# Later reads of PE's list results on VectorE, and gathers that skip empty lanes, in a sparse graph layer

**Trace summary.** How to read it: one execution, slowest core, us unless ns; L and a number is a source line. 1 busy time by engine, 2 the same in 40 slices (tenths; PEclk the granted TensorE clock), 3 DMA queues, 4 the chain that set the end, 5 groups by cost and what they waited for, 6 DMA issues and landing times.

```text
span 300.3 us, 3064 instructions
## 1 busy us (share of the span) xinstructions
PE 175.5 (58%) x722; PEld 136.7 (46%) x722; DVE 240.2 (80%) x535; ACT 186.9 (62%) x241; POOL 129.1 (43%) x175
## 2 busy tenths in 40 slices
PE   1415515425337993549339959699898866530930
PEld 0313414324225883338228748586665544320820
DVE  1798499899989989949998996999479499994150
ACT  2457876876788877897865767798712254442051
POOL 6010101101246510510616674747677888888110
PEclk9999977576556999758957997979799999995685
DMA  6999999999999999999999999995333355555112
GB/s 230 406 414 425 413 414 422 410 418 415 403 414 411 399 415 411 411 407 416 364 372 417 406 405 404 402 400 182 89 104 107 87 186 161 153 178 161 35 70 75
DMA packets 32331, 93.18 MB, mean 310 GB/s; under 512 B 4019, under 2 KB 16950, under 8 KB 32310
## 3 DMA queue, kind: packets, MB, share of 16 engines
q1 hardware_dynamic: 23094, 76.16, 63.6%
q0 software_dynamic: 4608, 12.59, 13.9%
q10 hardware_dynamic: 4608, 4.20, 4.1%
HBM read 84.54 MB, written 8.39 MB: 310 GB/s over the span
## 4 chain that ended last, share of the span: by engine, by line
DMA 27%; DVE 27%; PE 13%; issue 12%; ACT 8%; POOL 6%; SPq 2%; ACTq 2%; DVEq 0%
DMA s_raw<-in_adj_dram 25%; DVE s_found L568 13%; ACT s_junk L306 5%; PE s_bank L419 5%; PE s_bank L371 4%; POOL s_ring L494 4%; DVE s_spread L617 3%; PE s_bank L407 3%; DMA s_ring<-rows,s_lane_idx 2%; DVE s_raw L677 2%; DVE s_stats L681 2%; SPq L239 2%; DVE s_raw L674 2%; POOL s_stats L531 1%; ACTq L279 1%
## 5 line engine op out<-in xcount | busy, mean ns | idle before, releaser
L568 DVE FIND_INDEX8 s_found<-s_ones,s_raw 128x8 uint32<-128x1416 f32 (+1 forms) x96 | 150.8, 1582 | 0.0
L306 ACT ACTIVATE s_junk<-s_raw 128x4120 bf16<-128x4120 f32 x31 | 112.9, 3641 | 39.9 <-DMA s_raw<-in_adj_dram 39.8
L494 POOL DMA_INDIRECT s_ring<-rows,s_lane_idx x96 | 95.0, 989 | 31.3 <-issue 22.7
L371 PE MATMUL s_bank<-s_weights,s_x_cols 128*128 128x256 f32 x128 | 50.5, 563 | 67.1 <-ACT s_x_cols L266 44.9
L419 PE MATMUL s_bank<-s_ring,s_spread 128*128 128x256 f32 x192 | 61.7, 417 | 24.2 <-DMA s_ring<-rows,s_lane_idx 22.5
L371 PEld LDWEIGHTS s_bank<-s_weights,s_x_cols 128*128 128x128 f32 x128 | 35.1, 286 | 76.7 <-issue 64.9
L407 PE MATMUL s_bank<-s_acc,s_ident 128*128 128x256 f32 x160 | 52.5, 412 | 6.4 <-ACT s_acc L322 6.4
L419 PEld LDWEIGHTS s_bank<-s_ring,s_spread 128*128 128x128 f32 x192 | 36.9, 204 | 39.3 <-issue 15.5
L502 POOL TENSOR_SCALAR s_deg<-s_sums 128x2 f32<-128x2 f32 x15 | 3.7, 245 | 115.0 <-ACT s_junk L306 115.0
L407 PEld LDWEIGHTS s_bank<-s_acc,s_ident 128*128 128x128 f32 x160 | 32.0, 207 | 11.3 <-ACT s_acc L322 6.9
L336 ACT ACTIVATE s_raw<-s_raw,s_stats 128x256 f32<-128x256 f32 x32 | 16.7, 590 | 24.0 <-DVE s_stats L695 24.0
(11 more groups left out here) (68 smaller groups left out, 141.9 us busy)
## 6 DMA issues: line engine op xcount, KB each, us to landing
s_raw<-in_adj_dram SPq DMA_DIRECT2D x64, 704.0 KB, 11.5
s_raw<-in_adj_dram SPq DMA_DIRECT2D x32, 640.0 KB, 9.6
s_x_all<-in_x_dram SPq DMA_DIRECT2D x8, 512.0 KB, 10.8
rows<-s_acc ACTq DMA_DIRECT2D x32, 128.0 KB, 7.2
out_dram<-s_raw SPq DMA_DIRECT2D x16, 256.0 KB, 2.6
s_ring<-rows,s_lane_idx POOLq DMA_INDIRECT x96, 4.1
s_weights<-in_L_gnn_weightr_dram SPq DMA_DIRECT2D x1, 256.0 KB, 8.4
s_weights<-in_L_gnn_weightd_dram SPq DMA_DIRECT2D x1, 256.0 KB, 14.3
```

What stands on the lines that cost most here:

```text
L306: nc.scalar.activation(junk[:, :], raw[:, t % RAW, :], ACT.Abs, accum_out=sums[:, t:t + 1]).then_inc(sum_ok, 1)
L371: i = nc.tensor.matmul(h_banks[m % 2][:, v * C:(v + 1) * C], x_cols[:, m % 2, v * KC + k, :], weights[:, side, k, :], start=(k == 0), stop ...
L494: nc.gpsimd.indirect_dma_start(rows, None, tables[s], bass.IndirectOffsetOnAxis(ap=lane_idx[:, R * NS + s:R * NS + s + 1], axis=0)).then_i ...
L568: return nc.vector.max_index(found[:, t // BATCH % 2, t % BATCH, s, :], ones[:, 0:K], seg_cols(t, s, K))
```

**Timings so far.**

| what | value |
|---|---|
| time, median of 3 runs | 300.05 us (299.18 to 301.87) |
| the profiled execution's own time | 301.91 us |
| its span | 300.3 us |
| busy: VectorE, ScalarE, PE, GpSimd | 240.2, 186.9, 175.5, 129.1 us |
| DMA over the span | 93.18 MB, 310 GB/s |
| chain that ended last, by engine | DMA 27%, VectorE 27%, PE 13%, issue 12%, ScalarE 8%, GpSimd 6% |
| its largest lines | loads of `raw` 25%, the search (L568) 13%, ScalarE's sums (L306) 5% |

**Computes.**

```python
A = adj + eye(4096)                       # adj: 4096 x 4096 f32 of zeros and ones, two ones in a row on average
deg = A.sum(axis=1); dinv = rsqrt(deg)
A = A * dinv[:, None] * dinv[None, :]
h = concat([x[:2048] @ weightr, x[2048:] @ weightd])      # x: 4096 x 256, weights 256 x 256
out = leaky_relu(A @ h + bias, 0.01)
return layernorm(x + out, axis=-1)        # 4096 x 256 f32
```

**Patch.** VectorE takes each piece of the list chain that reads PE's results one search later: starts and reach behind the second search of a tile and not the first, steps and lanes behind the third and not the second. For the gathers of the load, the indirect DMA is given a bound (`WIDTHS[s] - 1`), and lanes whose index lies above it aren't fetched; their ring rows keep what was there. So GpSimd clears the whole ring once at the start, and `lanes_of` moves `lane_row` of lanes without an entry up by 256, out of the range of `spread`'s columns. The 46 late gathers are without a bound, as before.

```diff
+            nc.gpsimd.memset(ring[:, :, :], 0.0).then_inc(ring_ok, 1)
...
-            def gather(R, s):
+            def gather(R, s, skip=True):
...
                 if tables_seen == 0:
                     pool.wait_ge(zero_st, 16 * NS)
+                    pool.wait_ge(ring_ok, 1)
...
-                nc.gpsimd.indirect_dma_start(
-                    rows, None, tables[s],
-                    bass.IndirectOffsetOnAxis(ap=lane_idx[:, R * NS + s:R * NS + s + 1], axis=0)).then_inc(landed, 16)
+                index = bass.IndirectOffsetOnAxis(ap=lane_idx[:, R * NS + s:R * NS + s + 1], axis=0)
+                if skip:
+                    nc.gpsimd.indirect_dma_start(rows, None, tables[s], index,
+                                                 bounds_check=WIDTHS[s] - 1, oob_is_err=False).then_inc(landed, 16)
+                else:
+                    nc.gpsimd.indirect_dma_start(rows, None, tables[s], index).then_inc(landed, 16)
...
             for n, (R, s) in enumerate(LATE):
-                gather(R, s)
+                gather(R, s, skip=False)
...
             def lanes_of(j):
                 dve.wait_ge(lane_ps, j + 1)
-                nc.vector.tensor_copy(lane_row[:, cells_of(j)], lane_cols[:, :, K + 2])
...
-                    nc.vector.tensor_reduce(lane_idx[:, cells_of(j)], mask[:, :, :], AX.X, ALU.add).then_inc(lane_ok, 1)
+                    then(nc.vector.tensor_reduce(lane_idx[:, cells_of(j)], mask[:, :, :], AX.X, ALU.add))
+                then(nc.vector.tensor_tensor(kk[:, :], lane_idx[:, cells_of(j)],
+                                             widths[:, :, :].rearrange("p b s -> p (b s)"), ALU.is_ge))
+                nc.vector.scalar_tensor_tensor(lane_row[:, cells_of(j)], kk[:, :], float(2 * P), lane_cols[:, :, K + 2],
+                                               ALU.mult, ALU.add).then_inc(lane_ok, 1)
...
-                    if t % BATCH == 0 and 0 <= j < BATCHES and s == 0:
+                    if t % BATCH == 0 and 0 <= j < BATCHES and s == 1:
                         starts_of(j)
                         reach_of(j)
-                    if t % BATCH == 0 and 0 <= j < BATCHES and s == 1:
+                    if t % BATCH == 0 and 0 <= j < BATCHES and s == 2:
                         steps_of(j)
-                    if t % BATCH == 1 and 0 <= j < BATCHES and s == 1:
+                    if t % BATCH == 1 and 0 <= j < BATCHES and s == 2:
                         lanes_of(j)
```

More of the change, by code:

```diff
@@ L157, in sparse_path @@
     w_ld = [sem(f"w_ld{k}") for k in range(2)]
-    bias_ld, zero_st = sem("bias_ld"), sem("zero_st")
+    bias_ld, zero_st, ring_ok = sem("bias_ld"), sem("zero_st"), sem("ring_ok")
     row_st = [sem(f"row_st{t}") for t in range(TILES // 2)]
```

**After the run.** Change in run time: -0.4%.

The changed kernel takes 299.32 us (median; 298.13 to 300.52), the kernel before beside it 300.08 us (298.38 to 302.39): ratio 0.996, 95% interval 0.9941 to 0.9979. Its profiled execution has a span of 298.0 us. The direction was the one forecast and the time lies within the range, but by the ratio the change gave 1.2 us, about a quarter of the 5 us that were expected.

The account below looks back on a forecast made before the run. The prediction took the matrix load, some 203 us, to be bound by the DMA engines and VectorE together. The smaller saving, about 5.5 us, less 0.3 us for longer last lists, gave 300 - 5 = 295 us, between 289.5 and 300.0.

Parts of the forecast that it names:

- the 5 us that were expected: Whole kernel: the load shortens by about 5.5 us, less 0.3 us for longer last lists, so 300 - 5 = 295 us.
- The load is bound by the DMA engines and by VectorE at once, so it shortens by the smaller of the two savings: Matrix load, some 203 us: both run almost without pause, coupled through three buffers; the smaller saving counts, about 5.5 us.
- A third of the lanes is skipped, 5.8 us of DMA time, and the load gets that much shorter: Gathers in the load: 80 or 88 entries for 128 lanes, so 5.8 of 17.7 us of DMA time goes.
- Later reads put VectorE 6 to 7 us ahead: VectorE in the load: some 9 us less waiting for PE's starts, less 2.4 us for the longer tail of lanes_of.
- The part behind the load moves forward whole: After the load: late gathers stay and everything moves forward, less 0.3 us for the longer last lists.
- A dearer bounded gather on GpSimd could turn it round: GpSimd at the load's end: gathers cost double 948 ns, late gathers slip, some 304 us; slower by over 1% 0.11.
- The clearing of the ring: GpSimd at the start: lies before the first gather at 82.1 us, off the path, so it costs no time.

**Why the prediction was right in direction and wrong in size.**

**The main cause.** The skip took about a quarter of the gathers' DMA time away in the load (8.7% to 6.4% of the 16 engines), but unevenly, and a load waits for the last of its parts. A list is packed, so its empty lanes are always the last ones; four lanes are one packet, and in the trace of the changed kernel a third of the packets shrank to 16 bytes while nearly all others kept 4096. A load of the matrix counts as landed with the last of 16 parts, which are taken here for one of each of the 16 DMA engines. Late in the load (third segment of tile 29, of tiles 0 to 31) eight parts were there by 184.1 us and the other eight at 188.1 to 191.8 us; for tile 22 the first landing came 4.0 us earlier than before (138.1 and 142.1 us) and the last at the same 144.0 us. The run that proves it skips the same lanes in number and moves the same 10.19 MB in the gathers' queue, but lays the entries out so that nearly every packet loses one or two of its four lanes: 296.15 us, 0.9858 of the kernel before (0.9796 to 0.992), where the changed kernel is at 0.996 (0.9941 to 0.9979). The packed skip added nothing that can be measured: with VectorE's later reads alone and no skip the time was 0.9957 of before (0.9926 to 0.9987), and with the skip alone, packed as in the change, 0.9998 (0.9968 to 1.0027).

The Trainium skill, "DMA: Bandwidth & Descriptors", section "The descriptor swizzle", gives the map for a transfer to 128 partitions: engines 0 to 7 write partitions 0 to 63, engines 8 to 15 partitions 64 to 127, each in two blocks of four partitions that lie 32 apart. If the gathers follow that map, lists of 80 to 88 entries leave engines 0 to 7 with two full packets in each gather, and only engines 8 to 15 gain. The trace agrees as far as it goes, with 32 packets of four lanes for a gather of the kernel before and, after the change, eight landings ahead of eight; which engine is which its records don't say.

Step by step:

- *The load is bound by the DMA engines and by VectorE at once, so it shortens by the smaller of the two savings.* The runs fit this step. With the skip alone VectorE waited only 0.2 us for the matrix in the load, so it held up the searches itself, and nothing was gained; with VectorE's later reads alone it waited 5.9 us for the matrix, and 0.4% was gained. DMA time is worth much once every engine is freed: with next to no row fetched in the load the kernel took 288.3 us, 0.9617 of before. Whether evenly shared skips would pay without the later reads was not run.
- *A third of the lanes is skipped, 5.8 us of DMA time, and the load gets that much shorter.* This step failed. The share of the gathers' queue fell from 8.7% to 6.4% of 203 us, 4.7 us for the mean engine, so the quantity was nearly right. But the mean isn't what a load waits for: on the parts that land last the saving was about nothing, as the kernel with the later reads took the same time with the packed skip (0.996 of before) and without it (0.9957). The sum needed the busiest engine's share.
- *Later reads put VectorE 6 to 7 us ahead.* This was too high. The wait for the starts shrank by 6.1 us (15.3 to 9.2 us) where 9 were expected, and not all of that is the reads': with the skip alone, the reads in their old place, it was 11.2 us, and with the later reads alone 11.1. Between these traces the later reads account for 2 to 4 us. They brought 0.4% of the time, 1.3 us of 300.6, which is the whole gain of the change, so the direction came out right by them and not by the skip, from which the 5 us were taken, and that is luck in part.
- *The part behind the load moves forward whole.* Right: from the start of the last search to the end it was 92.2 us in the traced execution before, 92.6 us after the change and 92.7 us with the entries spread over the lanes.
- *A dearer bounded gather on GpSimd could turn it round.* It didn't: 1.00 us at the median against 0.95 us.

That nearly all of the 5 us expected was there to be had is shown by the run with the entries spread over the lanes: 4.5 us below the kernel before.

**What to carry to other kernels.**

When transfers get smaller, ask which DMA engine gets less, not how many bytes less: a load here ended with the last of its 16 parts, and a saving that always falls on the same lanes of a packed list can be worth nothing. Look at the spread of a load's 16 landings, since the mean share of the engines hides it; then lay the saved lanes out so that every engine has its part. And before laying a difference between two traces to a change, look at a third kernel that has the same time: here the skip alone had its last search at 205.36 us, as early as the changed kernel (205.37) and 2.7 us ahead of the kernel before, and yet no gain that could be measured.

**What was not expected of the hardware.**

The clearing of the ring, a GpSimd memset of 24 KB a partition, was thought to be out of the way, 76 us ahead of the first gather. It ran for 5.2 us, and a VectorE operation of 12 elements a partition that started beside it took 5.1 us, where it took 0.2 us before. From the timeline of the changed kernel, GpSimd and VectorE, and then of VectorE before:

```profile
5.67 5.22 POOL L477 MEMSET s_ring<- 128x6144 f32 x1
```
```profile
5.84 5.10 DVE L569 TENSOR_SCALAR s_pay<-s_own_lane 128x12 f16<-128x12 f32 x1 [4.58 <-POOL s_lane_cells L474]
```
```profile
5.84 0.20 DVE L564 TENSOR_SCALAR s_pay<-s_own_lane 128x12 f16<-128x12 f32 x1 [4.58 <-POOL s_lane_cells L474]
```

The first search then started at 11.05 us and not at 7.12 us. It left no trace further on: tile 11 landed at 75.5 us, and at 75.4 us before. The memset is what does it: with the later reads alone, a kernel without it, the operation took 0.20 us, and in every run that has it 4.5 to 5.1 us. In the run with the entries spread two other VectorE operations, a tensor_tensor and a tensor_reduce, ran beside the memset in 0.29 and 0.28 us; only this tensor_scalar stood until its end. The Trainium skill, "SBUF — State Buffer", section "Who interferes with whom", tells of a port pair that VectorE and GpSimd share as an exclusive lock; the two operations here end within 0.05 us of each other, which agrees with it.
